# Another order of the small segment-sum matmuls between the tile pairs of a graph kernel

### Which function is being tuned?

```python
msg = H[src] * norm[:, None]
out = jax.ops.segment_sum(msg, dst, num_segments=n)          # graph convolution
...
agg = jax.ops.segment_sum(edge_attr, edge_dst, num_segments=x.shape[0])
model_in = jnp.concatenate([x, agg, u[batch]], axis=1)
```

### What does the change do?

The pieces of `SUMS` are told by a range of groups instead of a half. The gathered rows of a tile are now summed by all four groups in one piece of eight matmuls (five pieces in a step), with the two halves of a gathered row in the outer loop and the groups in the inner one; before, they came in two pieces of two groups, some joined, with the halves innermost. The attribute pieces keep their two groups and two or three tiles, but stand behind other pairs: two pairs lie between the last piece of a chunk and the first of the next. The placing of the first product and of the first attribute sums comes one pair later, ScalarE's copies of the sums come one or two pairs earlier, and VectorE makes the second chunk's one-hot behind quad 3 instead of quad 4.

```diff
-        SUMS = {0: [(0, 0, 0), (0, 0, 1)], 1: [(3, 0, 0)], 2: [(0, 0, 2), (0, 0, 3), (0, 0, 4)], 3: [(3, 1, 0)],
-                4: [(0, 1, 0), (0, 1, 1)], 5: [(0, 1, 2), (0, 1, 3), (0, 1, 4)], 6: [(3, 0, 1)], 7: [(3, 1, 1)],
-                8: [(1, 0, 0), (1, 0, 1)], 9: [(1, 0, 2), (1, 0, 3), (1, 0, 4)], 10: [(3, 0, 2)],
-                11: [(1, 1, 0), (1, 1, 1)], 12: [(1, 1, 2), (1, 1, 3), (1, 1, 4)], 13: [(3, 1, 2), (3, 1, 3)],
-                14: [(2, 0, 0), (2, 0, 1)], 15: [(2, 0, 2), (2, 0, 3), (2, 0, 4)], 16: [(3, 0, 3), (3, 0, 4)],
-                17: [(2, 1, 0), (2, 1, 1)], 18: [(2, 1, 2), (2, 1, 3), (2, 1, 4)], 19: [(3, 1, 4)]}
+        ALL, FIRST, SECOND = range(0, CG), range(0, CG // 2), range(CG // 2, CG)
+        SUMS = {1: [(0, FIRST, 0), (0, FIRST, 1)], 2: [(0, FIRST, 2), (0, FIRST, 3), (0, FIRST, 4)],
+                3: [(0, SECOND, 0), (0, SECOND, 1)], 4: [(0, SECOND, 2), (0, SECOND, 3), (0, SECOND, 4)],
+                5: [(3, ALL, 0)], 6: [(3, ALL, 1)],
+                7: [(1, FIRST, 0), (1, FIRST, 1)], 8: [(1, FIRST, 2), (1, FIRST, 3), (1, FIRST, 4)],
+                9: [(1, SECOND, 0), (1, SECOND, 1)], 10: [(1, SECOND, 2), (1, SECOND, 3), (1, SECOND, 4)],
+                12: [(3, ALL, 2)],
+                13: [(2, FIRST, 0), (2, FIRST, 1)], 14: [(2, FIRST, 2), (2, FIRST, 3), (2, FIRST, 4)],
+                15: [(2, SECOND, 0), (2, SECOND, 1)], 16: [(2, SECOND, 2), (2, SECOND, 3), (2, SECOND, 4)],
+                17: [(3, ALL, 3)], 18: [(3, ALL, 4)]}
...
-                                    if p == 6:
+                                    if p == 5:
                                         save_sums(ATTR_NO[s, 0])
-                                    if p == 13:
+                                    if p == 11:
                                         save_sums(ATTR_NO[s, 1])
-                                    if p == 19 and gathers(s):
+                                    if p == 17 and gathers(s):
                                         save_sums(ATTR_NO[s, 2])
...
                                         make_attr_place(s, 0)
+                                        make_attr_hot(s, 1)
                                     if b == 4:
                                         if s >= 2:
                                             add("dense0", s - 2, 0, 0, 1)
-                                        make_attr_hot(s, 1)
...
-                            def sum_attr(s, k, a, held, loads, j, half, t, first):
+                            def sum_attr(s, k, a, held, loads, j, groups, t, first):
...
-                                for g in HALVES[half]:
+                                for g in groups:
                                     ins = pe.matmul(ps_sums[g * W:(g + 1) * W, 1, 0:P], hot[:, t, g, :],
...
-                            def sum_rows(k, half, t, first):
+                            def sum_rows(k, t, first):
...
                                 pe.wait_ge(gather_in[t], k * (16 * CG) + 16 * CG)
-                                for g in HALVES[half]:
-                                    for part in range(2):
+                                for part in range(2):
+                                    for g in range(CG):
                                         ins = pe.matmul(ps_sums[g * W:(g + 1) * W, 0, 0:P], half_hot[:, t, g, :],
                                                         gathered[:, t, g, part * P:(part + 1) * P],
                                                         start=(t == 0 and part == 0), stop=(t == GT - 1 and part == 1))
-                                if half == ROWS_LAST[t]:
-                                    ins.then_inc(rows_used, 1)
+                                ins.then_inc(rows_used, 1)
...
-                                    if p == 6 and old:
+                                    if p == 7 and old:
                                         place_dense(s, n0 + late, (n_like + late) % 2, side, 0)
                                     n = 1 + late if old else 0
-                                    if p == 8:
+                                    if p == 9:
                                         place_attr(s, a0, n0 + n, (n_like + n) % 2, side, 0, old)
```

More of the change, by code:

```diff
@@ L817, in gnn_kernel @@
         PART = [range(2 * NB * j // TILES, 2 * NB * (j + 1) // TILES) for j in range(TILES)]
-        SUMS = {0: [(0, 0, 0), (0, 0, 1)], 1: [(3, 0, 0)], 2: [(0, 0, 2), (0, 0, 3), (0, 0, 4)], 3: [(3, 1, 0)],
[5 rows of a table removed]
+        ALL, FIRST, SECOND = range(0, CG), range(0, CG // 2), range(CG // 2, CG)
[8 more added lines that the diff above has]
+                17: [(3, ALL, 3)], 18: [(3, ALL, 4)]}
         FEWER_SUMS = {p: [piece for piece in pieces if piece[0] < 2] for p, pieces in SUMS.items()}
-        HALVES = (range(0, CG // 2), range(CG // 2, CG))
-        ROWS_LAST = {t: [half for pieces in SUMS.values() for what, half, u in pieces if what == 3 and u == t][-1]
-                     for t in range(GT)}
         def gathers(s):
@@ L1166, in turn_product @@
                                 ins.then_inc(product_turned, 1)
-                            def sum_attr(s, k, a, held, loads, j, half, t, first):
-                                if half == 0 and t == 0:
+                            def sum_attr(s, k, a, held, loads, j, groups, t, first):
+                                if groups[0] == 0 and t == 0:
                                     if j == 2:
@@ L1181, in sum_attr @@
                                                     start=(t == 0), stop=(t == GT - 1))
-                                if half == 1 and t == GT - 1:
+                                if groups[-1] == CG - 1 and t == GT - 1:
                                     ins.then_inc(summed, 1)
-                            def sum_rows(k, half, t, first):
-                                if half == 0 and t == 0:
+                            def sum_rows(k, t, first):
+                                if t == 0:
                                     pe.wait_ge(rows_hots, k + 1)
@@ L1251, in step @@
                                             multiply(side, PART[TILES - LAG + q])
-                                    for what, part, t in (SUMS if gathers(like) else FEWER_SUMS).get(p, ()):
+                                    for what, groups, t in (SUMS if gathers(like) else FEWER_SUMS).get(p, ()):
                                         if what < 3:
@@ L1256, in step @@
                                             loads = i * 48 - (like + odd) * 24 + 16 * (a_like // 2 + 1)
-                                            sum_attr(s, k, a0 + what, a_like % 2, loads, what, part, t, first)
+                                            sum_attr(s, k, a0 + what, a_like % 2, loads, what, groups, t, first)
                                         else:
-                                            sum_rows(k, part, t, gathered_before(like) == 0)
+                                            sum_rows(k, t, gathered_before(like) == 0)
                                     if p == 3 and old:
```

### What does the profiler show before the change?

How to read it: one execution, slowest core, us unless ns; L and a number is a source line. 1 busy time by engine, 2 the same in 40 slices (tenths; PEclk the granted TensorE clock), 3 DMA queues, 4 the chain that set the end, 5 groups by cost and what they waited for, 6 DMA issues and landing times. The chain is left out here.

```text
span 1034.4 us, 23679 instructions
## 1 busy us (share of the span) xinstructions
PE 945.0 (91%) x9255; PEld 665.7 (64%) x9255; DVE 579.5 (56%) x1319; ACT 502.8 (49%) x867; POOL 630.7 (61%) x610
## 2 busy tenths in 40 slices
PE   2478489999999999999999999999999999997787
PEld 1356347666666666676667776666666666676545
DVE  7674766555555555555555655555555555541944
ACT  2144465554455444545545554554454445540485
POOL 4575371677777777777774377777777777710004
PEclk9977789999999999999999999999999999998889
DMA  6000563555555655545555354555655655522203
GB/s 180 11 1 3 151 227 115 192 188 156 196 167 179 195 157 186 191 151 196 170 175 187 123 193 152 192 186 157 197 164 181 195 154 189 189 69 79 62 20 104
DMA packets 87064, 154.65 MB, mean 150 GB/s; under 512 B 10966, under 2 KB 36884, under 8 KB 87004
## 3 DMA queue, kind: packets, MB, share of 16 engines
q1 hardware_dynamic: 71004, 121.11, 36.5%
q0 software_dynamic: 16000, 32.80, 10.9%
HBM read 147.46 MB, written 6.41 MB: 149 GB/s over the span
## 5 line engine op out<-in xcount | busy, mean ns | idle before, releaser
L958 POOL DMA_INDIRECT gathered<-scaled_h_table,index x500 | 546.9, 1094 | 250.3 <-issue 143.5
L970 ACT CAST counts_sb<-ps_counts 128x588 f16<-128x588 f32 x560 | 383.9, 687 | 408.3 <-PE ps_counts L1149 391.5
L1155 PE MATMUL ps_product<-counts_sb,table_sb 128*128 128x240 f16 x2744 | 438.2, 264 | 0.0
L1149 PE MATMUL ps_counts<-key_hot,lo_hot 128*128 128x294 bf16 x1120 | 329.2, 298 | 13.8 <-DVE key_hot L1032 12.4
L1155 PEld LDWEIGHTS ps_product<-counts_sb,table_sb 128*128 128x128 f16 x2744 | 266.0, 97 | 43.7
L1032 DVE TENSOR_TENSOR key_hot<-key,iota_key 128x1176 bf16<-128x1176 f16 x280 | 213.8, 763 | 0.0
L1027 DVE TENSOR_TENSOR lo_hot<-src_lo,iota_key 128x512 bf16<-128x512 f16 x280 | 118.8, 424 | 104.8 <-PE ps_counts L1149 104.7
L1179 PE MATMUL ps_sums<-attr,attr_hot 128*32 128x128 f32 x2240 | 166.8, 279 | 3.7 <-DMA attr<-in_edge_attr_dram 3.7
L1149 PEld LDWEIGHTS ps_counts<-key_hot,lo_hot 128*128 128x128 bf16 x1120 | 111.4, 101 | 82.8 <-issue 37.5
L1179 PEld LDWEIGHTS ps_sums<-attr,attr_hot 128*32 128x32 f32 x2240 | 106.3, 109 | 48.9 <-issue 48.6
L1090 DVE TENSOR_TENSOR acc<-acc,ps_product 128x96 f32 (+1 forms) x137 | 37.2, 271 | 161.3 <-PE ps_product L1210 150.2
(11 more groups left out here) (219 smaller groups left out, 718.4 us busy)
## 6 DMA issues: line engine op xcount, KB each, us to landing
attr<-in_edge_attr_dram SPq DMA_DIRECT2D x80, 1280.0 KB
gathered<-scaled_h_table,index POOLq DMA_INDIRECT x500
acc<-in_x_dram SPq DMA_DIRECT2D x4, 768.0 KB, 8.6
scaled_h_table<-table_sb SPq DMA_DIRECT2D x12, 256.0 KB, 2.3
xs<-in_x_dram SPq DMA_DIRECT2D x12, 256.0 KB, 5.4
out_dram<-y_ring SPq DMA_DIRECT2D x12, 256.0 KB, 2.3
attr<-in_edge_attr_dram SPq DMA_DIRECT2D x2, 320.0 KB, 3.4
attr<-in_edge_attr_dram SPq DMA_DIRECT2D x1, 640.0 KB
```

The costliest lines, as they stand in the source:

```text
L958: pool.indirect_dma_start(gathered[:, n % GATHERS, g, :], None, table, bass.IndirectOffsetOnAxis(ap=index[:, s * CG + g, t:t + 1], axis=0) ...
L970: act.copy(counts_sb[s % 2][:, :, 2 * k * WT:(2 * k + 2) * WT] .rearrange("p h (t n) -> p t h n", n=WT), ps_counts[n % 2][:, :, 0:KEYS].re ...
L1149: pe.matmul(ps_counts[pair % 2][:, c, 0:KEYS], lo_hot[:, b, part, :, c], key_hot[:, b, part, :, c], start=True, stop=True).then_inc(built, 1)
L1155: ins = pe.matmul(ps_product[side][:, 0:SLOTS], table_sb[:, h, low, :], counts_sb[side][:, h, :], start=(part == 0), stop=(part == 2 * NB ...
```

### How long did it take before?

| what | value |
|---|---|
| median of 3 runs | 1036.19 us (1035.28 to 1038.48) |
| profiled execution, its own time | 1036.11 us |
| its span | 1034.4 us |
| TensorE matmul busy | 945.0 us (91%) |
| VectorE busy | 579.5 us (56%) |
| ScalarE busy | 502.8 us (49%) |
| GpSimd busy | 630.7 us (61%) |
| mean granted TensorE clock | 0.965 |

### What was expected?

The prediction took TensorE to bound the kernel in the main loop. It counted 7.5 us for fewer rows pieces plus a less sure 4 us for matmuls side by side, and expected 1025 us, within 1014 to 1034.

### Did it help?

New time over old: 0.9675, so faster.

The changed kernel takes 1004.48 us (median of 10 runs, 1002.23 to 1009.55) against 1038.37 us for the kernel before in the same comparisons: ratio 0.9675, 95% interval 0.965 to 0.970. It is 33.9 us faster, three times what was forecast.

What follows compares the result with a forecast made beforehand.

Steps and rivals of the forecast that it cites:

- TensorE's stream sets the time, and that the kernel gets faster: Main loop: TensorE, busy 99.63 of 100 us, bounds; whatever leaves its stream leaves the end time unless another engine is late.
- 0.10 us for entering and leaving a piece, so 7.5 us for three pieces fewer: Rows pieces, eight before and five after: 0.30 us less in each of 25 gathering steps, 7.5 us, called firm.
- 0.03 us a matmul, with another 0.03 us a piece for matmuls that may run side by side: Rows pieces: each matmul costs 0.03 us; overlap may take 0.03 us off each of 125 pieces, another 4 us, less sure.
- the halves of a row outermost bring the running side by side: Inside a rows piece: with halves outermost, four matmuls in a row write different 32-column groups and may overlap; 4 us.
- the moved pieces count for nothing: Attribute pieces on TensorE: they keep their sizes and only move, so nothing was counted for them.
- VectorE as the danger, with an attribute one-hot ahead of a quad: One-hot (0.82 us) before quad (0.42 + 0.76 us): 0.5 us too long in 25 steps loses 12.5 us, giving 1041 us; no chance stated.

### Why was the prediction wrong: right place and direction, sizes too small and one wait left out?

The main cause of the outcome is that the gathered rows of a tile are summed by all four groups in one piece: with the rows merged alone, attribute pieces left where they were, the kernel already took 1005.91 us against 1037.63, 32 of the 33.9 us. TensorE's stream is full in the loop (busy for 99.63 of 100 us before), so what that stream loses the kernel gains. A gathering step went from 29.51 to 28.15 us, and the 1.36 us are accounted for by what three other runs measured one by one: three pieces fewer at 0.22 us (0.66), ten rounds fewer at 0.053 us (0.53; a round is one matmul in each group that the piece uses), and a wait of 0.17 us gone. Over 25 gathering steps that is 34.0 us; the timed difference is 33.9.

- **That TensorE's stream sets the time, and that the kernel gets faster:** right. It was busy for 100.00 of 100 us after the change.
- **0.10 us for entering and leaving a piece, so 7.5 us for three pieces fewer:** this step failed first, a term of the sum with too small a size. The prediction compared the stretch from a piece's first matmul to the next count matmul, and so left out the 0.10 us between the last product matmul and the piece (a count matmul and two products are followed by the next count matmul after 0.33 us, by a piece after 0.43). With two of the five pieces cut in two, the step grew by 0.44 us: 0.22 us a piece. Three pieces fewer gave 0.66 us a step (16.5 us), not 0.30 (7.5 us). The Trainium skill, page "TensorEngine Tiling (Array Packing)", section "Key Properties", says that changing the tiling mode drains TensorE. The traces agree as far as the gap ahead goes: with the rows merged alone, a placing of full width behind three products started 0.47 us after its count matmul, only 0.03 later than the next count matmul would, a 32-column piece after 0.53. That all of the 0.22 us is such a drain is not shown.
- **0.03 us a matmul, with another 0.03 us a piece for matmuls that may run side by side:** this step failed too. What counts is how many matmuls stand in line in the fullest group. Eight matmuls by two groups take 0.34 us, by four groups 0.23; with five pieces of eight kept but four of them by two groups, the kernel took 1018.02 us, 13.5 above the change. Before, the eight pieces had six times two rounds and twice four, 20 in all; after, five times two. The ten rounds saved are 0.53 us a step (13 us), where 4 us were counted. Those 4 us hold a slip besides: 0.03 us is an eighth of the eight matmuls' 0.24 us and not the quarter that it is called; a quarter would have given 7.5 us, still too little. The same section of that page of the Trainium skill says that different tiles of the array can load weights and multiply in parallel; the counts of matmuls under way at the start of a piece, two before and four after, agree.
- **That the halves of a row outermost bring the running side by side:** wrong reason. With the order put back, groups outermost, the changed kernel took 1004.78 us and a step 28.19 us, 0.04 more. That four matmuls run at once hangs on four groups being in the piece, not on their order. My first explanation after the result made the same mistake, and expected 15 us from that order.
- **That the moved pieces count for nothing:** not quite. In the kernel before, the first rows piece started 0.15 us late in each step, behind ScalarE's copy of the last rows sums and VectorE's one-hots, which ended at the same moment; which of them would have held it alone was not tried. Exchanging that piece with the next one alone shortened the step by 0.17 us and made the kernel before 4.4 us faster (ratio 0.996, 0.994 to 0.998). This wait was missed because the idle times of the page's groups name only 2.5 us for all rows matmuls; the distance between the starts of two rows of the timeline shows it. The moved attribute pieces bring nothing of their own, but keep a new wait away: with rows merged and attributes unmoved, the third chunk's first piece started up to 0.2 us late behind ScalarE's copy of the second chunk's sums.
- **VectorE as the danger, with an attribute one-hot ahead of a quad:** it did not come about. The gathering steps after the change last 28.15 us one like the other, and from 200 to 900 us no piece in the timeline starts later than its usual 0.43 us (behind two products) or 0.53 (behind three). In 500 us of the loop after the change the only wait of TensorE's weight loads for VectorE is 0.2 us in all:

```profile
PEld ps_sums L1178 <- DVE attr_hot L1039: 0.2, 1, 0.2
```

### What carries over to other kernels?

Where matmuls of 32 columns are scattered between full ones, count the visits (how often the stream turns to such a piece) and the matmuls of the fullest column group, not all matmuls: here a visit cost 0.22 us and a round 0.05 us whether two or four groups took part, so one piece by all four groups beats two by two. The twelve attribute pieces of a step still go by two groups; merging those was not tried. Measure such a cost by comparing a stretch with the piece to one without it, from the last instruction ahead to the first one behind, since the gap ahead of a piece stands in no group's busy time. When a stretch between a result and its next use gets shorter, look for the copy that now ends too late, and move the user before you look further.

### What did the runs show of the hardware that was not expected?

Matmuls into different groups of 32 columns run at once even when neighbours in the program write the same group: with the two halves of each group one behind the other a piece of eight by four groups took 0.24 us, against 0.23 with the halves outermost, and not the 0.34 us of a piece by two groups. The records do not name the group of a matmul, so how the engine lines them up stays open.
